# Two token lanes through attention, experts, attention, experts: normalisation moved to ScalarE, statistics behind the sum, one lane's expert sum moved to TensorE

## The chip, the cores and the metric

The kernel runs on the 8 cores of one Trainium2 chip. Each core works on two of the 16 sequences, and no core talks to another. The metric is the device time of the slowest core, in microseconds (us). TensorE, VectorE, ScalarE, GpSimd and SyncE are called PE, DVE, ACT, POOL and SP in the profile.

## The reference, cut to what matters

```python
x = x + _L0_attn_a_ref(_layernorm(x), ...)   # causal, 16 heads of 64; itself returns its input plus its output
x = x + _L0_ffn_ref(_layernorm(x), ...)      # 8 experts of 128x128, the best 2 of each token, weighted
x = x + _L0_attn_b_ref(_layernorm(x), ...)   # 16 heads of 8, biases, scores times exp(-alpha |i-j|)
x = x + _L0_ffn_ref(_layernorm(x), ...)

def _layernorm(x, axis=-1, eps=1e-05):
    m = jnp.mean(x, axis=axis, keepdims=True)
    v = jnp.var(x, axis=axis, keepdims=True)
    return (x - m) / jnp.sqrt(v + eps)

def _L0_ffn_ref(x, Wg, bg, We, be):
    gate = softmax(x @ Wg + bg)              # top 2 kept, divided by their sum
    y = einsum('bsi,eoi->bseo', x, We) + be
    return einsum('bseo,bse->bso', y, gate_sparse)
```

x is (16, 512, 128) in float32. A core holds 512 tokens of each of its sequences as 4 tiles of 128 tokens by 128 features.

## The kernel before

**Lanes and stages.** The two sequences of a core are lane 0 and lane 1. Each lane goes through five stages: attention A (64 units of a head and a query tile), tail A (output product, residual, the first mixture of experts), head B (layer norm, queries, keys and values of the second attention), attention B (64 units) and tail B (output product, residual, the second mixture of experts). A stage is a row of slots; `run` walks through the slots with lane 1 four slots (OFFSET) behind lane 0. Every engine has a program of its own, and each of these programs walks through the same slots, so the order of work on an engine is fixed by the slot numbers at the head of the file: lane 0's piece of a slot comes first, then lane 1's piece of its own slot four lower. Engines wait for each other by semaphores, each counted up to a value. A piece that waits holds up all that stands behind it on its engine.

**The mixture.** Slots are counted from the stage's start; NORM_AT is 6, GATE_AT 11, SCALE_AT 18, and a tail has 24 slots. PE makes eight products of a tile with four experts each (`expert_half`, n = 0 to 7, tile n // 2), into three banks R0 to R2 of the lane. The first four (tiles 0 and 1) are copied to SBUF by ACT (`keep_product`) and weighted and summed on DVE (`mix`, L891, four steps of four instructions, each of them one tile and one expert). The last four (tiles 2 and 3) are weighted by ACT while it copies them out of PSUM (`scale_product`, L698, four instructions of 128x128 for each product) and are summed either on PE by products with the identity matrix into bank O (`sum_scaled`, L1141 the bias, L1143 the sum), or, for tile 2 (POOL_TILE) where POOL_SUMS[stage][lane] is true, on POOL by four additions (`sum_tile`, L455 and L459). Before, POOL_SUMS is true for stage B in both lanes and false in stage A. The gates are transposed on PE (`transpose_gates`, L1150), copied by ACT (`transposed_gates`, L705) and multiplied with the experts' biases on PE (`expert_biases`, L1157). `finish_mix` (DVE, L904) adds bank O to the tiles: after it the lane's stage has its result in `stream`, which is the half `tokens[:, 0]` of a buffer.

**Head B.** DVE takes the statistics of `stream` (`deviations`: L791, L806, L809), POOL raises variance plus eps to the power -1/2 (`inverse_deviation`, L433), DVE subtracts the mean and multiplies (`normalise`, L815, four tiles, into `normed`, which is `tokens[:, 1]`), PE turns the tiles (`transpose_input`, L1111), ACT copies the result (`transposed_input`, L554), PE makes queries and keys (`query_key_b`, L1179), ACT copies them (L571), DVE splits each into a rounded half (L971, a cast) and a rest (L973). When both are split (`halves_ready` at 2), SP and ACT start DMAs that stack the rows for attention B (`stack_rows`, L274; for lane 0 six of the first eight on SP, two on ACT; for lane 1 four and four). The first score product of a lane (L1355) waits for all eight. PE runs 24 products of the identity with itself (`keep_clock`, L1190, CLOCK_TURNS) between lane 1's values and the first scores. POOL also clears the buffer for the values (`pad_values`, L488, L490), which `value_b` (DVE, L979) waits for.

**Head of tail B.** After attention B, DVE divides lane 1's last heads by their sums (`normalise_quad`, L987, L990) while PE runs HEAD_TURNS products of the identity (L1190 again), and then turns lane 1's heads (`turn_heads_b`, L1410); ACT copies them (L679), PE projects them (L1417). In the same slots lane 0 is at its layer norm: L815 on DVE, L1111 on PE, L554 on ACT, L782 on DVE, and the gate's product behind it.

The slot numbers of head B before:

```python
GROUP_AT, KEEP_AT, TURN_AT, NORMALISE_AT = 1, 3, 4, 5
NORMALISE_B_AT = [1, 3]
...
            def head_b(l, k):
                if k == 0:
                    dve.wait_ge(mixed[l], 3)
                    deviations(l, B, 0, stream[l])
                if k == NORMALISE_B_AT[l]:
                    normalise(l, B, 0, stream[l])
```

## Time and profile before

| what | value |
|---|---|
| time, median of 3 runs | 392.34 us (392.33 to 393.12) |
| time of the profiled execution | 392.2 us |
| its span, core 4, the slowest | 390.4 us |
| spans of the 8 cores | 387.9 to 390.4 us |
| busy: PE, DVE, ACT, POOL | 340.7, 247.0, 259.6, 182.7 us |
| attention A of core 4 (first to last mask, L931) | 26.61 to 184.3 us |
| last sum of tail A, lane 0 and lane 1 (L904) | 224.22, 231.05 us |
| first score product of attention B (L1355) | 243.16 us |
| lane 1's heads turned after attention B (L1410) | 360.21 us |
| last sum of tail B, lane 1 (L904) | 387.01 us |

All times inside the execution are microseconds from the first instruction of the core, here core 4's. The span is from the first to the last instruction; the time is taken around the whole launch and is 1.8 us more. A timeline row merges instructions of one form that follow each other: its start, the time from the first one's start to the last one's end, engine, line, operation, output and inputs, sizes and the count; a bracket at its end gives the engine's idle time before it and what ended it. Durations of neighbours overlap, as the engines are pipelined: sixteen instructions in 4.31 us come at a pace of 0.27 us. In the windows PEclk is the granted clock of TensorE as a share of 2.4 GHz.

### The profile page before, as it was taken

How to read it: one execution, taken by the hardware profiler on the slowest of the kernel's cores; microseconds unless marked ns; L12 is line 12 of the kernel's file. 1: busy time of each engine (PE TensorE's matmuls, PEld its weight loads, DVE VectorE, ACT ScalarE, POOL GpSimd, SP SyncE). 2: the span in 40 equal slices, each digit the busy share in tenths (PEclk: the TensorE clock that was granted, in tenths of full speed). 3: DMA queues.
4: the chain of work that ended last, by engine and by line, in shares of the span. 5: the costliest groups of instructions: out<-in, count | busy, mean ns of one | idle time of the engine just before them, and what ended most of it. 6: DMA issues, size and time to landing. Idle time of an engine off the chain costs nothing.

```text
span 390.4 us, 10701 instructions; the slowest of 8 cores (387.9 to 390.4 us)
## 1 busy us (share of the span) xinstructions
PE 340.7 (87%) x3708; PEld 251.1 (64%) x3708; DVE 247.0 (63%) x1001; ACT 259.6 (66%) x700; POOL 182.7 (47%) x293
## 2 busy tenths in 40 slices
PE   0587898899889998899899987899999999998993
PEld 0355665666557665665698875666667666766782
DVE  1676655554555455552047795887878878755797
ACT  1349898999999999996203931476767667572382
POOL 2515333433444444444411040898788878772133
PEclk9999899999999999998999999699999999999999
DMA  6830000000000000000000004615114000000001
GB/s 173 234 42 3 0 3 3 1 2 2 3 1 2 3 3 2 2 0 3 2 0 2 0 3 75 121 26 84 26 30 82 6 2 4 2 2 2 1 3 54
DMA packets 11365, 9.78 MB, mean 25 GB/s; under 512 B 2704, under 2 KB 8752, under 8 KB 11312
## 3 DMA queue, kind: packets, MB, share of 16 engines
q1 hardware_dynamic: 9680, 7.86, 10.0%
q10 hardware_dynamic: 1632, 1.25, 1.5%
q8 instruction: 30, 0.49, 0.5%
q14 instruction: 23, 0.19, 0.2%
HBM read 4.38 MB, written 0.52 MB: 13 GB/s over the span
## 4 chain that ended last, share of the span: by engine, by line
PE 65%; DVE 12%; issue 11%; ACT 5%; DMA 4%; POOL 2%; SPq 1%; DVEq 0%; ACTq 0%; POOLq 0%
PE R L1370 9%; PE O L1322 8%; PE O L1218 7%; PE R L1246 7%; PE R L1265 5%; PE O L1103 5%; PE R L1355 5%; PE O L1104 3%; DMA heads_a<-in 3%; PE O L1105 3%; DVE tokens L891 3%; PE R L1304 3%; PE O L1355 2%; ACT units L618 2%; DVE units L931 2%
## 5 line engine op out<-in xcount | busy, mean ns | idle before, releaser
L473 POOL TENSOR_SCALAR units<-units,inverse_sum 128x128 f32<-128x128 f32 (+3 forms) x128 | 66.4, 532 | 98.7 <-DVE inverse_sum L920 98.5
L482 POOL TENSOR_SCALAR units<-units,max_b 128x512 f32<-128x512 f32 x128 | 86.6, 694 | 29.4 <-DVE max_b L1008 29.2
L931 DVE CUSTOM_DVE_ANT_0 units<-R,causal 128x128 f32<-128x128 f32 (+3 forms) x128 | 57.9, 485 | 62.7 <-issue 30.0
L658 ACT ACTIVATE probs_t<-R 128x512 f32<-128x512 f32 x128 | 68.6, 614 | 41.2 <-PE R L1370 40.8
L618 ACT ACTIVATE units<-units,neg_max 128x128 f32<-128x128 f32 (+3 forms) x128 | 72.6, 574 | 5.5 <-DVE neg_max L931 5.5
L1008 DVE CUSTOM_DVE_ANT_0 units<-R,decay 128x512 f32<-128x512 f32 x86 | 56.5, 686 | 14.4 <-issue 11.6
L1370 PE MATMUL R<-ident,units 64*128 64x64 f32 x1024 | 56.2, 230 | 1.4 <-POOL units L482 0.8
L605 ACT ACTIVATE probs_t<-R 128x128 f32<-128x128 f32 (+3 forms) x128 | 49.4, 444 | 6.2 <-PE R L1265 5.9
L1370 PEld LDWEIGHTS R<-ident,units 64*128 64x128 f32 x1024 | 48.7, 142 | 5.5 <-issue 2.1
L1246 PE MATMUL R<-parts 64*128 64x384 f32 (+3 forms) x384 | 48.9, 349 | 0.6 <-ACT probs_t L605 0.5
L1265 PE MATMUL R<-ident,units 64*128 64x64 f32 x640 | 34.2, 229 | 14.0 <-DVE neg_max L931 10.2
L1265 PEld LDWEIGHTS R<-ident,units 64*128 64x128 f32 x640 | 28.9, 141 | 23.0 <-issue 15.0
L1355 PE MATMUL R<-parts 64*128 64x512 f32 x86 | 40.5, 503 | 2.6 <-DMA parts<-heads_a 0.7
L1218 PE MATMUL O<-probs_t,tokens 128*64 128x512 f32 (+3 forms) x256 | 39.3, 450 | 1.5 <-issue 1.5
L1246 PEld LDWEIGHTS R<-parts 64*128 64x128 f32 x384 | 31.2, 189 | 11.2 <-issue 7.5
L1008 DVE CUSTOM_DVE_ANT_0 units<-O,decay 128x512 f32<-128x512 f32 x42 | 28.8, 686 | 8.6 <-issue 8.6
L1322 PE MATMUL O<-probs_t,heads_a 128*32 128x256 f32 x512 | 31.0, 382 | 1.1 <-DVE tokens L990 1.1
L1218 PEld LDWEIGHTS O<-probs_t,tokens 128*64 128x64 f32 x256 | 18.1, 140 | 20.7 <-issue 17.0
L618 ACT ACTIVATION_READ_ACCUMULATOR units<-units,neg_max 128x1 f32 x128 | 27.0, 211 | 0.0
L433 POOL TENSOR_TENSOR rstd<-var_eps,minus_half 128x4 f32<-128x4 f32 x8 | 8.3, 1040 | 38.7 <-DVE var_eps L809 38.7
L1355 PEld LDWEIGHTS R<-parts 64*128 64x128 f32 x86 | 16.4, 198 | 12.3 <-DVE max_b L1008 7.4
L1322 PEld LDWEIGHTS O<-probs_t,heads_a 128*32 128x32 f32 x512 | 16.0, 109 | 12.1 <-issue 3.4
(146 smaller groups left out, 589.1 us busy)
## 6 DMA issues: line engine op xcount, KB each, us to landing
parts<-heads_a SPq DMA_DIRECT2D x58, 64.0 KB, 2.4
heads_a<-in SPq DMA_DIRECT2D x2, 512.0 KB, 10.8
tokens<-in SPq DMA_DIRECT2D x2, 256.0 KB, 6.0
probs_t<-in ACTq DMA_DIRECT2D x2, 256.0 KB, 6.8
probs_t<-in SPq DMA_DIRECT2D x2, 256.0 KB, 9.5
wo_sb<-in SPq DMA_DIRECT2D x1, 512.0 KB, 13.4
out<-tokens SPq DMA_DIRECT2D x4, 128.0 KB, 1.9
decay<-in SPq DMA_DIRECT2D x1, 448.0 KB, 6.8
```

The source lines that it names most:

```text
L473: nc.gpsimd.tensor_scalar(probs_a[l][:, m % P_SLOTS[A], 0:cols], probs_a[l][:, m % P_SLOTS[A], 0:cols], inverse_sum[l][:, m:m + 1], 1.0, A ...
L482: nc.gpsimd.tensor_scalar(logits_b[l][:, m % P_SLOTS[B], :], logits_b[l][:, m % P_SLOTS[B], :], -1.0, max_b[l][:, m:m + 1], ALU.mult, ALU. ...
L618: nc.scalar.activation(probs_a[l][:, e % P_SLOTS[A], 0:cols], probs_a[l][:, e % P_SLOTS[A], 0:cols], ACT.Exp, scale=-1.0, bias=neg_max[l][ ...
L658: nc.scalar.activation(probs_tb[l][:, t // 2 % PT_SLOTS_B, :, P * (i % 2):P * (i % 2) + P].rearrange("p j (a c) -> p a j c", a=2), turned_ ...
L931: nc.vector.tensor_tensor_reduce(out=probs_a[l][:, n % P_SLOTS[A], 0:cols], in0=scores_bank(l, n)[:, 0:cols], in1=causal[:, SEQ - cols:SEQ ...
L1008: nc.vector.tensor_tensor_reduce(out=logits_b[l][:, e % P_SLOTS[B], :], in0=single_bank(l, e), in1=decay[:, first:first + SEQ], scale=1.0, ...
L1218: mm = nc.tensor.matmul(O[l][DK * hh:DK * hh + DK, P * j:SEQ], v_a[l][:, j, DK * (h % V_HEADS):DK * (h % V_HEADS) + DK], probs_t[l][:, h % ...
L1246: mm = nc.tensor.matmul(scores_bank(l, n)[:, 0:cols], q[rows, slot, queries], k[rows, slot, 0:cols], start=(which == 0), stop=(which == 2))
L1265: mm = nc.tensor.transpose(to[:, half, HALF_P * j:HALF_P * j + HALF_P], of[rows, P * j:P * j + P], ident[rows, rows])
L1322: mm = nc.tensor.matmul(shared_bank[ROW * hh:ROW * hh + ROW, HALF * half:HALF * half + HALF], v_b[l][:, j, QUAD * g + hh:QUAD * g + hh + 2 ...
L1355: nc.tensor.matmul(single_bank(l, n), q_stack[l][rows, g, P * i:P * i + P], k_pad[l][rows, 2 * (g % 2) + hh // 2, :], start=True, stop=Tru ...
L1370: mm = nc.tensor.transpose(to[:, half, HALF_P * j:HALF_P * j + HALF_P], of[rows, P * j:P * j + P], ident[rows, rows])
```

## The change

Seven edits, all in the order or the place of work:

1. `normalise(l, B, 0)` moves from DVE to ACT in both lanes (NORMALISED_BY_ACT). DVE now computes only `shift` = -mean * rstd (128x4, one instruction) and ACT computes Identity(x * rstd + shift) in four instructions of 128x128.
2. `deviations(l, B, 0)` moves on DVE from slot 0 of head B to the last slot of tail A, right behind `finish_mix`.
3. On POOL `inverse_deviation(l, B, 0)` goes ahead of `pad_values(l)`.
4. `transpose_input(l, B, 0)` of lane 0 moves on PE from slot 4 to slot 3.
5. In tail A ACT copies the turned gates ahead of the first scaled product, not behind the second, and PE adds the bias products a slot earlier.
6. POOL_SUMS of stage B, lane 1 becomes false: tile 2 is summed on PE.
7. HEAD_TURNS goes from 16 to 8.

```diff
--- before.py
+++ after.py
@@ -56,7 +56,7 @@
 MIXED_PRODUCTS = 2 * MIX_TILES
 SCALED_PRODUCTS = len(PRODUCTS) - MIXED_PRODUCTS
 POOL_TILE = MIX_TILES
-POOL_SUMS = [[False, False], [True, True]]
+POOL_SUMS = [[False, False], [True, False]]
 POOL_STEPS = 4
 MIXED = EXPERTS * MIX_TILES
 MIX_STEPS = 4
@@ -83,9 +83,11 @@
 PRODUCT_AT = [0, 0, 1, 2, 3, 3, 4, SCALE_GAP + 1]
 HEAD_ORDER = [0, 2, 1, 3]
 CLOCK_TURNS = 24
-HEAD_TURNS = 16
+HEAD_TURNS = 8
 GROUP_AT, KEEP_AT, TURN_AT, NORMALISE_AT = 1, 3, 4, 5
-NORMALISE_B_AT = [1, 3]
+TURN_INPUT_AT = [3, 4]
+NORMALISED_BY_ACT = [(B, 0)]
+NORMALISE_B_AT = [0, 3]
 STACK_AT = [0, 5, 16, 32]
 STACKS = [(r, pair) for r in range(REPS) for pair in range(2)]
 STACKS_BY_ACT = [2, 4]
@@ -177,6 +179,7 @@
         stats, mean_var = sbs("stats", [P, TILES, 6]), sbs("mean_var", [P, TILES, 2])
         var_eps, rstd = sbs("var_eps", [P, TILES]), sbs("rstd", [P, TILES])
 
+        shift = sbs("shift", [P, TILES])
         z, ze = sbs("z", [P, TILES, EXPERTS]), sbs("ze", [P, TILES, EXPERTS])
         gates, gates_t = sbs("gates", [P, TILES, ROW]), sbs("gates_t", [P, P])
         g1, g2, g3 = sbs("g1", [P, TILES, EXPERTS]), sbs("g2", [P, TILES, EXPERTS]), sbs("g3", [P, TILES, EXPERTS])
@@ -235,6 +238,7 @@
         x_loaded, stored = sems("x_loaded"), sems("stored")
 
         ln_step, rstd_ready, normed_ready = sems("ln_step"), sems("rstd_ready"), sems("normed_ready")
+        shift_ready = sems("shift_ready")
         xt_psum, xt_ready, xt_split = sems("xt_psum"), sems("xt_ready"), sems("xt_split")
 
 
@@ -512,9 +516,9 @@
 
             def head_b(l, k):
                 if k == 0:
+                    inverse_deviation(l, B, 0)
+                if k == 1:
                     pad_values(l)
-                if k == 1:
-                    inverse_deviation(l, B, 0)
 
             def tail_b(l, k):
                 if k == 4:
@@ -577,6 +581,14 @@
                 act.wait_ge(keys_zeroed[l], 1)
                 for r, pair in STACKS[-STACKS_BY_ACT[l]:]:
                     stack_rows(act, l, 0, r, pair)
+
+            def normalise(l, stage, j, src):
+
+                if (stage, j) in NORMALISED_BY_ACT:
+                    act.wait_ge(shift_ready[l], NORMALISED_BY_ACT.index((stage, j)) + 1)
+                    for i in range(TILES):
+                        nc.scalar.activation(normed[l][:, i, :], src[:, i, :], ACT.Identity, bias=shift[l][:, i:i + 1],
+                                             scale=rstd[l][:, i:i + 1]).then_inc(normed_ready[l], 1)
 
             def keep_part(l, c):
 
@@ -706,6 +718,8 @@
 
             def mixture(l, stage, k):
 
+                if k == NORM_AT[stage] + 2:
+                    normalise(l, stage, 1, resid[l])
                 if k == NORM_AT[stage] + 4:
                     transposed_input(l, stage, 1)
                 for n, at in enumerate(PRODUCT_AT[:MIXED_PRODUCTS]):
@@ -713,9 +727,11 @@
                         keep_product(l, stage, n)
                 if k == GATE_AT[stage] + 2:
                     exponentials(l, stage)
+                if k == SCALE_AT[stage] and stage == A:
+                    transposed_gates(l, stage)
                 if 0 <= k - SCALE_AT[stage] < SCALED_PRODUCTS:
                     scale_product(l, stage, MIXED_PRODUCTS + k - SCALE_AT[stage])
-                if k == SCALE_AT[stage] + 1:
+                if k == SCALE_AT[stage] + 1 and stage == B:
                     transposed_gates(l, stage)
 
             def head_a(l, k):
@@ -735,6 +751,8 @@
                 mixture(l, A, k)
 
             def head_b(l, k):
+                if k == [2, 3][l]:
+                    normalise(l, B, 0, stream[l])
                 if k == 5:
                     transposed_input(l, B, 0)
                 if k == 7:
@@ -811,6 +829,10 @@
             def normalise(l, stage, j, src):
 
                 dve.wait_ge(rstd_ready[l], nth(stage, 2, j + 1))
+                if (stage, j) in NORMALISED_BY_ACT:
+                    nc.vector.scalar_tensor_tensor(out=shift[l][:, :], in0=mean_var[l][:, :, 0], scalar=-1.0, in1=rstd[l][:, :],
+                                                   op0=ALU.mult, op1=ALU.mult).then_inc(shift_ready[l], 1)
+                    return
                 for i in range(TILES):
                     nc.vector.tensor_scalar(normed[l][:, i, :], src[:, i, :], mean_var[l][:, i, 0:1], rstd[l][:, i:i + 1],
                                             ALU.subtract, ALU.mult).then_inc(normed_ready[l], 1)
@@ -1060,11 +1082,11 @@
                 if k == NORM_AT[A] + 2:
                     normalise(l, A, 1, resid[l])
                 mixture(l, A, k)
-
-            def head_b(l, k):
-                if k == 0:
+                if k == TAIL_SLOTS[A] - 1:
                     dve.wait_ge(mixed[l], 3)
                     deviations(l, B, 0, stream[l])
+
+            def head_b(l, k):
                 if k == NORMALISE_B_AT[l]:
                     normalise(l, B, 0, stream[l])
                 if k == 7:
@@ -1427,7 +1449,7 @@
                         expert_half(l, stage, n)
                 if k == SCALE_AT[stage]:
                     transpose_gates(l, stage)
-                if k == SCALE_AT[stage] + 2:
+                if k == SCALE_AT[stage] + 1 + stage:
                     expert_biases(l, stage)
                 if MIXED_PRODUCTS + k - SCALE_AT[stage] - 2 in summed_products(stage, l):
                     sum_scaled(l, stage, MIXED_PRODUCTS + k - SCALE_AT[stage] - 2)
@@ -1453,7 +1475,7 @@
                 mixture(l, A, k)
 
             def head_b(l, k):
-                if k == 4:
+                if k == TURN_INPUT_AT[l]:
                     transpose_input(l, B, 0)
                 if k == 6:
                     query_key_b(l)
```

Names in the orders below end in the lane's number. **DVE between the variance of lane 1 and lane 0's values, head B, before:**

```order
L809 TENSOR_SCALAR var_eps1<-mean_var1 128x4 [waits ln_step1]
L971 CAST heads_a0<-probs_t0 128x512 [waits qkb_plain0]
L973 TENSOR_TENSOR heads_a0<-probs_t0,heads_a0 128x512 [waits qkb_hi0]
L815 TENSOR_SCALAR tokens1<-tokens1,mean_var1,rstd1 128x128 [waits rstd_ready1]
L815 TENSOR_SCALAR tokens1<-tokens1,mean_var1,rstd1 128x128 x3
L971 CAST heads_a0<-probs_t0 128x512 [waits qkb_plain0]
L973 TENSOR_TENSOR heads_a0<-probs_t0,heads_a0 128x512 [waits qkb_hi0]
L979 TENSOR_TENSOR heads_a0<-O0,bv_bias 128x4x16x8 [waits values_padded0,vb_psum0]
```

and of the change:

```order
L827 TENSOR_SCALAR var_eps1<-mean_var1 128x4 [waits ln_step1]
L993 CAST heads_a0<-probs_t0 128x512 [waits qkb_plain0]
L995 TENSOR_TENSOR heads_a0<-probs_t0,heads_a0 128x512 [waits qkb_hi0]
L833 SCALAR_TENSOR_TENSOR shift1<-mean_var1,rstd1 128x4 [waits rstd_ready1]
L993 CAST heads_a0<-probs_t0 128x512 [waits qkb_plain0]
L995 TENSOR_TENSOR heads_a0<-probs_t0,heads_a0 128x512 [waits qkb_hi0]
L1001 TENSOR_TENSOR heads_a0<-O0,bv_bias 128x4x16x8 [waits values_padded0,vb_psum0]
```

The four instructions L815 between lane 0's two splits have become one of 128x4, and the second split stands behind it.

**POOL from the last sum of tail A to the last power, before:**

```order
L488 MEMSET heads_a0 128x1088 [waits mixed0]
L490 MEMSET heads_a0 128x68 [waits values_zeroed0]
L433 TENSOR_TENSOR rstd0<-var_eps0,minus_half 128x4 [waits ln_step0]
L488 MEMSET heads_a1 128x1088 [waits mixed1]
L490 MEMSET heads_a1 128x68 [waits values_zeroed1]
L433 TENSOR_TENSOR rstd1<-var_eps1,minus_half 128x4 [waits ln_step1]
```

and of the change:

```order
L437 TENSOR_TENSOR rstd0<-var_eps0,minus_half 128x4 [waits ln_step0]
L492 MEMSET heads_a0 128x1088 [waits mixed0]
L494 MEMSET heads_a0 128x68 [waits values_zeroed0]
L437 TENSOR_TENSOR rstd1<-var_eps1,minus_half 128x4 [waits ln_step1]
L492 MEMSET heads_a1 128x1088 [waits mixed1]
L494 MEMSET heads_a1 128x68 [waits values_zeroed1]
```

Each power stands ahead of its own lane's clearing, and lane 1's clearing now follows its power.

**ACT behind the last scaled product of lane 0 in tail A, before:**

```order
L698 ACTIVATE heads_a1<-R1,gates1 128x128 [waits gates_ready1,experts_done1]
L698 ACTIVATE heads_a1<-R1,gates1 128x128 x3
L698 ACTIVATE heads_a1<-R2,gates1 128x128 [waits gates_ready1,experts_done1]
L698 ACTIVATE heads_a1<-R2,gates1 128x128 x3
L705 ACTIVATE gates_t1<-O1 128x128 [waits gt_psum1]
L698 ACTIVATE heads_a1<-R0,gates1 128x128 [waits gates_ready1,experts_done1]
L698 ACTIVATE heads_a1<-R0,gates1 128x128 x3
L698 ACTIVATE heads_a1<-R1,gates1 128x128 [waits gates_ready1,experts_done1]
L698 ACTIVATE heads_a1<-R1,gates1 128x128 x3
L554 ACTIVATE probs_t0<-O0 128x512 [waits xt_psum0]
```

and of the change:

```order
L717 ACTIVATE gates_t1<-O1 128x128 [waits gt_psum1]
L710 ACTIVATE heads_a1<-R1,gates1 128x128 [waits gates_ready1,experts_done1]
L710 ACTIVATE heads_a1<-R1,gates1 128x128 x3
L710 ACTIVATE heads_a1<-R2,gates1 128x128 [waits gates_ready1,experts_done1]
L710 ACTIVATE heads_a1<-R2,gates1 128x128 x3
L710 ACTIVATE heads_a1<-R0,gates1 128x128 [waits gates_ready1,experts_done1]
L710 ACTIVATE heads_a1<-R0,gates1 128x128 x3
L710 ACTIVATE heads_a1<-R1,gates1 128x128 [waits gates_ready1,experts_done1]
L710 ACTIVATE heads_a1<-R1,gates1 128x128 x3
L590 ACTIVATE tokens0<-tokens0,shift0,rstd0 128x128 [waits shift_ready0]
L590 ACTIVATE tokens0<-tokens0,shift0,rstd0 128x128 x3
L558 ACTIVATE probs_t0<-O0 128x512 [waits xt_psum0]
```

The copy of lane 1's gates stands ahead of all four scaled products of that lane, and lane 0's normalisation behind them.

## Rows read from the trace of the kernel before

**Rows 1.** The page: the span
```profile
span 390.4 us, 10701 instructions; the slowest of 8 cores (387.9 to 390.4 us)
```

**Rows 2.** The chain of waits, 215 to 250 us: start, us, engine, tile, line
```profile
233.58 1.12 POOL rstd L433
234.73 1.11 DVE tokens L815 x4
...
236.93 0.70 SPq L274
...
240.54 2.37 DMA parts<-heads_a
```

**Rows 3.** Timeline of PE, 212 to 256 us: start, us, engine, line, operation, count, idle before
```profile
223.01 0.27 PE L1150 MATMUL O<-ident,gates 128*128 128x128 f32 x1
...
223.94 0.48 PE L1103 MATMUL R<-we_hi,parts 128*128 128x512 f32 x1
...
224.72 0.61 PE L1157 MATMUL O<-be_sb,gates_t 128*128 128x128 f32 x4
...
229.19 1.10 PE L1111 MATMUL O<-ident,tokens 128*128 128x128 f32 x4
...
239.69 2.78 PE L1190 MATMUL R<-ident 128*128 128x128 f32 x24
243.16 0.46 PE L1355 MATMUL R<-parts 64*128 64x512 f32 x1 [0.69 <-DMA parts<-heads_a]
```

**Rows 4.** Timeline of DVE, 348 to 391 us
```profile
359.35 1.28 DVE L815 TENSOR_SCALAR tokens<-resid,mean_var,rstd 128x128 f32<-128x128 f32 x4
...
380.95 1.61 DVE L891 SCALAR_TENSOR_TENSOR tokens<-heads_a,gates,tokens 128x128 f32<-128x128 f32 x2
...
383.21 3.70 DVE L891 SCALAR_TENSOR_TENSOR tokens<-heads_a,gates,tokens 128x128 f32<-128x128 f32 x12
387.01 0.62 DVE L904 TENSOR_TENSOR tokens<-tokens,O 128x256 f32<-128x256 f32 x2
```

**Rows 5.** Timeline of ACT, 212 to 256 us
```profile
219.03 4.31 ACT L698 ACTIVATE heads_a<-R,gates 128x128 f32<-128x128 f32 x16
```

**Rows 6.** Timeline of DVE, 212 to 256 us
```profile
224.95 1.13 DVE L891 SCALAR_TENSOR_TENSOR tokens<-heads_a,gates,tokens 128x128 f32<-128x128 f32 x4
...
231.05 0.42 DVE L904 TENSOR_TENSOR tokens<-tokens,O 128x256 f32<-128x256 f32 x1
...
233.41 0.42 DVE L971 CAST heads_a<-probs_t 128x512 fp32r<-128x512 f32 x1
```

**Rows 7.** Timeline of POOL, 212 to 256 us
```profile
225.10 1.00 POOL L488 MEMSET heads_a<- 128x1088 f32 x1 [16.92 <-DVE tokens L904]
...
227.68 1.07 POOL L433 TENSOR_TENSOR rstd<-var_eps,minus_half 128x4 f32<-128x4 f32 x1 [1.30 <-DVE var_eps L809]
```

**Rows 8.** Timeline of ACT, 348 to 391 us
```profile
361.34 0.59 ACT L554 ACTIVATE parts<-O 128x512 fp32r<-128x512 f32 x1
```

**Rows 9.** Timeline of POOL, 348 to 391 us
```profile
358.50 1.28 POOL L444 TENSOR_TENSOR resid<-tokens,bo_sb 128x512 f32<-128x512 f32 x1
...
381.11 2.76 POOL L455 TENSOR_TENSOR heads_a<-heads_a 128x512 f32<-128x512 f32 x3 [0.76 <-ACT heads_a L698]
```

**Rows 10.** Timeline of PE, 348 to 391 us
```profile
358.46 1.91 PE L1190 MATMUL R<-ident 128*128 128x128 f32 x16
360.21 0.60 PE L1410 MATMUL R<-ident,tokens 128*128 128x128 f32 x4
...
381.34 0.91 PE L1157 MATMUL O<-be_sb,gates_t 128*128 128x128 f32 x6 [0.26 <-ACT gates_t L705]
```

**Rows 11.** Windows of core 4: us, busy of PE, PEld, DVE, ACT, POOL; PEclk, DMA, GB/s
```profile
247.00:255.00 8.00, 7.86 (x98) 6.47 (x96) 7.02 (x23) 4.63 (x9) 7.53 (x12) 0.61 0.62 103
...
363.00:377.00 14.00, 14.00 (x74) 11.29 (x73) 11.85 (x59) 7.82 (x22) 1.21 (x2) 1.00 0.01 2
```

**Rows 12.** Windows of core 5: the same columns
```profile
234.00:240.00 6.00, 5.67 (x25) 3.72 (x26) 3.06 (x6) 1.56 (x3) 0.00 (x0) 0.72 0.49 87
```

## The prediction, made before the changed kernel ran

> **What bounds the kernel now.** I read the page first, for the span of the slowest core [rows 1], then the chain of waits around the two places that the change touches, then each engine's timeline there. The page's shares of busy time say little here, since the two attentions fill most of the span and are left alone. Between them and behind them the chain jumps from engine to engine, so one asks at each wait what comes last.
>
> Between the attentions the chain runs through lane 1's power on POOL at 233.58, DVE's normalisation of lane 1 (234.73, 1.11 us), the second split of lane 0's keys behind it, and from 236.93 through six DMA issues of SP, the last at 240.54 with 2.37 us to landing [rows 2]. What the reader is to see: lane 0's DMAs wait for DVE, which was held up by lane 1's work. The first score product of attention B comes at 243.16, 6.23 us after the first issue, released by that DMA [rows 3]. At the very end DVE is last: its mixing instructions of lane 1 run until the last sum at 387.01 [rows 4], and only the result's DMA follows.
>
> **The change between the attentions.**
>
> *Gates copied earlier (ACT).* Sixteen scaled copies ran from 219.03 in 4.31 us, a pace of 0.27 us, eight of lane 0 and eight of lane 1 [rows 5]. PE turns lane 1's gates only at 223.01 to 223.28 [rows 3], and ACT now waits for that before lane 1's first scaled copy: it stands still from about 221.2 to 223.3, then copies the gates (one 128x128 copy, some 0.2 of pace), then scales: the first product is ready at 223.5 + 1.1 = 224.6, the last at 223.5 + 4.3 = 227.8. PE's last expert product of lane 1, before at 223.94 [rows 3], needs the bank of the first, so it starts at 224.65, 0.7 late; the bias products behind it go from 224.72 to 225.4. This edit is a loss of 0.7 us on PE in lane 1. For lane 0 the earlier copy is worth 0.1 at most, as PE is full there, and lane 0's last sum stays where it is.
>
> *Statistics behind the sum, the power ahead of the clearing.* DVE did a mixing step of lane 1 (1.13 us from 224.95 [rows 6]) ahead of the statistics, and POOL's clearing (225.10) was over before the power could start at 227.68 [rows 7]. Without that step the power starts at 226.65 and ends at 227.7. The clearing is moved behind it; its reader, the addition into the values, comes after 235, so it costs nothing there.
>
> *Normalisation on ACT.* DVE pays one instruction of 128x4 instead of about 1.0 (1.11 less overlap) in each lane; its cost is between nothing and the 0.42 of a cast of 512 elements [rows 6], and I take 0.2. ACT is free at 227.8 and has the shift at 227.9: four 128x128 instructions at the pace of rows 5 last until 229.1. Their source is SBUF, not PSUM as in that row. Bounds for the four are 1.1 by that pace and 2.4, four of the 0.59 that a copy of 128x512 takes [rows 8]; I take the lower, which has the size right. Each 0.1 more is 0.1 on PE's last sum of lane 1.
>
> *PE's order.* Lane 1's biases and four sums took 229.19 - 224.72 = 4.47 us [rows 3]. Now three of the four are done at 225.4 + 4.47 - 0.9 = 228.95, then lane 0's tokens are turned, waiting for the last tile until 229.1 and done at 229.35, then the last sum ends at 230.25, with its result at 230.4. DVE has finished mixing by 230.1, so now PE is last: the sum of lane 1 goes from 231.05 [rows 6] to 230.4, a gain of 0.6 only, the gates' wait having eaten the rest.
>
> *Lane 1's power and lane 0's split.* The power of lane 1 goes from 233.58 to 232.95 and ends at 234.05. The first split (233.41 before [rows 6]) is done by then. Then DVE has the shift and, at 234.2, the cast of the second split. But POOL, whose clearing of lane 1 now stands behind the power, starts it at 234.05, for 1.00 us (the row of 225.10 [rows 7]). Do they collide? Two rows bear on it. DVE's mixing at 224.95 ran beside that very clearing in its usual 1.13 [rows 6]. DVE's L815 at 359.35 took 1.28 instead of 1.11 for four: it ran beside POOL's addition from 358.50 to 359.78 [rows 4, 9]. So some DVE instructions with one tensor in SBUF are held by POOL. The cast is of L815's kind, and its 0.42 for 512 elements says that it is a fast form. Bounds are 0 and 0.85 (held until 235.05); I take 0.85. Then the split is done at 235.05 + 0.42 + 0.7 = 236.2, against 236.93: a gain of 0.7. Unheld it is done at 235.4, and PE's 24 identity products (239.69, 2.78 us [rows 3]), which move by 0.6 only with lane 1's tokens, are last, at 241.9: a gain of 1.25.
>
> The Trainium skill, page "SBUF — State Buffer", section "Who interferes with whom", says that a cast in a two-port mode and any GpSimd instruction exclude each other for the whole instruction, while a DVE instruction with two SBUF inputs is held only by one that reads. By it the gain here is 0.7, by the row of 224.95 alone 1.25.
>
> I take 0.7: first score product at 242.45. The 117 us from there to 360.21 [rows 3, 10] are untouched. In it TensorE is for a while at 1.2 GHz (0.61 of 2.4 GHz as the mean of 247 to 255, DVE and POOL busy for 7.02 and 7.53 of 8 us [rows 11]), which the shift leaves.
>
> **The change at the end.**
>
> *HEAD_TURNS.* Sixteen identity products hold PE from 358.46 to 360.21, when lane 1's heads are turned [rows 10]; eight end at 359.35, and the heads, divided on DVE just ahead of L815 (359.35 [rows 4]), are ready at 359.45. That gives 0.7 to lane 1. Lane 0's copy on ACT, at 361.34 behind lane 1's [rows 8], needs the last tile of L815, over at 360.63 [rows 4], and can start at 360.9. All that follows hangs on it, PE being busy for 14.00 of the 14 us from 363 to 377 [rows 11]: a gain of 0.5.
>
> *Lane 1's tile 2 on PE.* POOL's three additions (381.11, 2.76 us [rows 9]) go. DVE paid for them: two mixing instructions at 380.95 took 1.61 us, not 0.6 (four take 1.13 [rows 6]), and twelve at 383.21 took 3.70 [rows 4], not 3.2 (three times 1.13, less 0.1 at each joint); both are 1.5 us together. PE gets two sums more. The same order of lane 1 was priced above in tail A at 4.47 us; from 381.34 [rows 10] it ends at 385.8, result at 386.0, while DVE would be ready at 385.5. So PE is last, and the gain is 387.01 - 386.0 = 1.0.
>
> **Sum.** 0.7 + 0.5 + 1.0 = 2.2 us. The profiled execution took 392.2 us (span 390.4 [rows 1]), which gives 390.0; the median of the runs is 0.14 above it, so the forecast is **390.1 us**.
>
> **Rivals.**
> - *The cast is not held.* Gain 1.25 + 1.5 = 2.75: 389.6. For it: the row of 224.95. Against it: L815. A small further gain is possible if lane 0's earlier turn lets more move up.
> - *Only the end pays.* The slowest core's clock falls between 234 and 242, as core 5's has (0.72 over six microseconds [rows 12], about 3.4 us at 1.2 GHz, so some 1.7 us of PE work more, partly in gaps). Idle time of PE before lane 1's tokens grows a little. The middle gains nothing: 390.8.
> - *The end gives 0.5 instead of 1.5*, because lane 1's sums are late on ACT, or DVE's long instructions had another reason than POOL: 391.1.
> - *Slower: TensorE's clock falls behind attention B.* The eight dropped products filled PE while DVE divides the heads. If PE then drops to 1.2 GHz as long as it did near 247 to 255 (0.61 over 8 us is about 6.2 us at the lower level [rows 11]) inside 363 to 377, where it works without a gap, 6.2 us at half rate do the work of 3.1: a loss of 3.1 against a gain of 2.2, so 393.2. It decides from 4.4 us at the lower level on. Against it: the gap that is opened is 0.15 us.
> - *It doesn't do what it says*, in that ACT's wait for lane 1's gates costs PE more than 0.7 and the end is hidden too: no change, 392.3.
>
> The Trainium skill, page "TensorE: Matmul & The Clock Gate", Part 1, says that the engine's clock follows how busy it has been of late. By that rule dropping filler work speaks against this change; its time would be the 393.2 above.
>
> **Chances.** Forecast 0.45, cast not held 0.22, only the middle lost 0.11, the end short 0.06, no change 0.07, slower 0.09. The measurement of this kernel can tell about 0.2%, 0.8 us, from no change; the first four cases are faster by more, though the worst ends of them touch it. Faster 0.83, same 0.08, slower 0.09. The range holds the first four with their bounds: from 388.9 (nothing held, the end worth DVE's full 1.5, a few tenths more from lane 0) to 391.4.
>
> **What would show it.** Lane 1's sum in tail A at 230.4 and released by PE; the cast behind the shift longer than 0.42, some 1.2; SP's first issue at 236.2; the first score product at 242.45; ACT idle ahead of lane 1's gates' copy; lane 1's heads turned at 358.8 (359.5 less the 0.7 of the middle); at the end DVE waiting for PE for some 0.5 us and four mixing instructions in 1.13 again once POOL is done with lane 0. Wrong would be: a low granted clock in 360 to 377, a first score product later than 243, or DVE still last at the end.

## The result, and the profile after

The changed kernel takes **393.63 us** (median of 20 runs) against 392.36 us for the kernel before in the same comparison, a ratio of 1.0029 with a 95% interval of 1.0017 to 1.0041: slower by 0.3%, where 390.1 us was forecast. Some runs of either kernel were disturbed by a lower clock on one die and take up to 423 us; all ratios here leave those out.

The page of the profiled execution gives the span and, in its second line here, TensorE's granted clock in 40 slices, in tenths:

```profile
span 391.6 us, 10715 instructions; the slowest of 8 cores (387.8 to 391.6 us)
...
PEclk9999899999999999998999996789999999999999
```

The page is core 7's, the slowest. In what follows I show core 4, as before; its span went from 390.4 to 391.1 us. Since lane 0's last sum of tail A comes at 220.7 to 224.4 us on the eight cores, as the start of the kernel varies, all later times are best counted from it. Per core, the first score product of attention B came 18.94 to 19.86 us after that sum before, and now comes 20.54 to 21.84 us after it. The last sum of tail B came 26.8 us after lane 1's turned heads before, and now comes 26.0 us after on five cores and 27.55 us on three.

**Between the attentions.** The chain of waits of core 4, from lane 0's last sum to the first score product (start, us, engine, tile, line):

```profile
222.07 0.83 DVE tokens L926 x3
...
224.61 1.06 POOL rstd L437
...
225.89 1.66 ACT tokens L590 x4
...
227.92 0.91 PE O L1165 x8
228.85 0.83 DVE tokens L926 x3
...
231.38 1.12 POOL rstd L437
...
232.72 1.66 ACT tokens L590 x4
...
234.79 0.61 ACT probs_t L558
...
235.53 3.75 PE R L1201 x4
239.28 1.71 PE O L1206 x8
240.99 2.92 PE R L1212 x24
```

The reader is to see that no DMA is in it any more. Before, the chain went from lane 1's power to lane 0's split and its DMA [rows 2]; now it goes through ScalarE's normalisation of both lanes (L590) and then through TensorE alone: queries and keys in 3.75 us, values in 1.71, identity products in 2.92. VectorE's timeline shows the split:

```profile
228.85 0.42 DVE L926 TENSOR_TENSOR tokens<-tokens,O 128x256 f32<-128x256 f32 x1 [0.86 <-PE O L1165]
...
232.52 0.16 DVE L833 SCALAR_TENSOR_TENSOR shift<-mean_var,rstd 128x4 f32<-128x4 f32 x1 [0.17 <-POOL rstd L437]
232.60 1.12 DVE L993 CAST heads_a<-probs_t 128x512 fp32r<-128x512 f32 x1
```

Lane 1's last sum waits for PE, as forecast, but comes 6.78 us after lane 0's, where it came 6.83 after it before. The cast behind the shift takes 1.12 us in place of 0.42: it is held by the clearing that GpSimd now does at this moment. ScalarE's rows:

```profile
221.18 0.28 ACT L717 ACTIVATE gates_t<-O 128x128 f32<-128x128 f32 x1 [1.85 <-PE O L1172]
...
225.89 1.65 ACT L590 ACTIVATE tokens<-tokens,shift,rstd 128x128 f32<-128x128 f32 x4 [0.30 <-DVE shift L833]
```

ACT waits 1.85 us for lane 1's gates, and the four normalising instructions take 1.65 us. TensorE's rows, which answer to [rows 3]:

```profile
223.34 0.61 PE L1179 MATMUL O<-be_sb,gates_t 128*128 128x128 f32 x4
...
230.49 1.05 PE L1206 MATMUL O<-bv_sb,probs_t 128*128 128x128 f32 x8
233.27 1.49 PE L1133 MATMUL O<-ident,tokens 128*128 128x128 f32 x4 [1.73 <-ACT tokens L590]
235.53 2.04 PE L1201 MATMUL R<-probs_t,bq_sb 128*128 128x512 f32 x2 [0.78 <-ACT probs_t L558]
...
240.78 3.12 PE L1212 MATMUL R<-ident 128*128 128x128 f32 x24
```

The bias products stand 1.27 us behind lane 0's last sum, against 0.50 before. TensorE is idle for 1.73 us ahead of lane 1's tokens, then turns them in 1.49 us of which most is waiting, and waits again. The queries and keys that follow take 2.04 and about 1.9 us; the same two products of lane 0 took 1.10 and 1.02. The windows say why (us, busy time of PE, PEld, DVE, ACT, POOL; then granted clock, DMA share, GB/s):

```profile
232.00:234.00 2.00, 0.66 (x2) 0.28 (x2) 1.80 (x4) 1.28 (x4) 1.82 (x3) 1.00 0.00 0
234.00:236.00 2.00, 1.12 (x3) 0.77 (x4) 1.05 (x2) 0.97 (x2) 0.00 (x0) 0.66 0.07 12
236.00:238.00 2.00, 2.00 (x3) 0.68 (x3) 0.00 (x0) 0.33 (x1) 0.00 (x0) 0.50 0.88 164
238.00:240.00 2.00, 2.00 (x7) 1.26 (x6) 1.12 (x2) 1.04 (x2) 0.00 (x0) 0.50 0.54 86
240.00:242.00 2.00, 2.00 (x14) 2.00 (x14) 1.12 (x2) 0.01 (x1) 0.00 (x0) 0.63 0.00 0
```

From about 234.6 to 241.5 us TensorE runs at 1.2 GHz. Before it fell it had worked 0.66 of 2 us. Before the change this core was at full clock here; four of the eight cores had a fall half as long (about 3.4 us, a mean clock of 0.89 over 228 to 243 us), the other four none. After it all eight have one: seven of them for 6.8 us (a mean of 0.77 or 0.78 over that stretch), core 5 for 3.4 us. Core 5's first score comes at +20.54 us, those of the seven at +21.54 to +21.84.

**At the end.** DVE's rows, which answer to [rows 4]:

```profile
383.91 3.23 DVE L913 SCALAR_TENSOR_TENSOR tokens<-heads_a,gates,tokens 128x128 f32<-128x128 f32 x12
387.78 0.42 DVE L926 TENSOR_TENSOR tokens<-tokens,O 128x256 f32<-128x256 f32 x1 [0.64 <-PE O L1165]
```

The twelve mixing instructions take 3.23 us instead of 3.70, and the last sum waits 0.64 us for PE. That is the forecast. But on this core the whole end is later (TensorE's rows and windows):

```profile
360.21 0.66 PE L1432 MATMUL R<-ident,tokens 128*128 128x128 f32 x4
...
363.23 0.24 PE L1125 MATMUL O<-wg_hi,parts 128*128 128x8 f32 x1 [0.52 <-DVE parts L800]
...
364.77 0.77 PE L1125 MATMUL R<-we_hi,parts 128*128 128x512 f32 x1
...
368.07 0.40 PE L1127 MATMUL R<-we_hi,parts 128*128 128x512 f32 x1
```

```profile
362.00:364.00 2.00, 1.48 (x14) 1.31 (x13) 1.61 (x7) 0.36 (x1) 0.00 (x0) 1.00 0.00 0
364.00:366.00 2.00, 2.00 (x10) 1.81 (x10) 1.59 (x12) 0.00 (x0) 0.54 (x1) 0.59 0.00 0
366.00:368.00 2.00, 2.00 (x6) 1.58 (x6) 1.51 (x8) 0.88 (x2) 0.48 (x1) 0.56 0.02 4
368.00:370.00 2.00, 2.00 (x13) 1.63 (x12) 0.75 (x4) 1.81 (x5) 0.00 (x0) 1.00 0.00 0
```

The product at 364.77 takes 0.77 us, the one at 368.07 takes 0.40: the clock is at half for 3.4 us, inside the stretch where TensorE has no gap. Ahead of that stretch TensorE now waits 0.52 us for DVE's split of lane 0's tokens, which comes only 0.25 us sooner behind the first score than before, while lane 1's heads turn 0.7 us sooner (the gap that this edit opens had been put at 0.15 us). Cores 1, 3 and 4 have this fall, none had it before.

### The profile page after: what moved, and what is told of

Read it like the earlier page. It is cut to its first block, busy times and chain, and to the rows that moved or that the text cites. A ratio compares the mean times of both kernels' runs of the same rounds, so it can differ in the third digit from the quotient of the medians.

```text
span 391.6 us, 10715 instructions; the slowest of 8 cores (387.8 to 391.6 us)
## 1 busy us (share of the span) xinstructions
PE 344.6 (88%) x3716; PEld 253.8 (65%) x3716; DVE 244.5 (62%) x995; ACT 262.9 (67%) x708; POOL 179.6 (46%) x289
## 4 chain that ended last, share of the span: by engine, by line
PE 68%; issue 10%; DVE 8%; ACT 7%; DMA 3%; POOL 1%; SPq 0%; DVEq 0%; ACTq 0%; POOLq 0%
PE R L1392 8%; PE O L1344 7%; PE O L1240 7%; PE R L1268 6%; PE R L1287 5%; PE O L1125 5%; PE R L1377 5%; DMA heads_a<-in 3%; PE O L1126 3%; PE O L1127 3%; PE R L1326 3%; PE O L1377 2%; PE O L1165 2%; ACT units L630 2%; DVE units L953 2%
## 5 line engine op out<-in xcount | busy, mean ns | idle before, releaser
L1240 PEld LDWEIGHTS O<-probs_t,tokens 128*64 128x64 f32 x256 | 18.1, 140 | 20.7 <-issue 16.5
```

The source lines that it names most:

```text
L1240: mm = nc.tensor.matmul(O[l][DK * hh:DK * hh + DK, P * j:SEQ], v_a[l][:, j, DK * (h % V_HEADS):DK * (h % V_HEADS) + DK], probs_t[l][:, h % ...
```

## The experiments

Theories at the start: **C**, the clock: the change opens idle time on TensorE, ahead of lane 1's tokens and behind attention B, and the clock that falls there costs more than the change saves. **W**, the waits: ScalarE's slower instructions and its wait for the gates cost the time by themselves. Later C was split into **G** (the length of the idle time decides) and **N** (the place of the normalisation on ScalarE does).

All fourteen kernels at a glance; the counts of cores are of one profiled execution each. "Score" is the first score product after lane 0's last sum of tail A, lowest to highest of the eight cores of the profiled execution; "late" counts cores whose score is more than 0.5 us behind the lowest time this order of work reaches at full clock (for the changed kernel and e1 that of e2, 18.84; e5 has all its cores below full clock there, at 0.84 to 0.92 in the mean of 224 to 245 us); "end" is the last sum of lane 1 after its turned heads on a core at full clock; "fallen" counts cores below full clock between 358 and 376 us. The ratio is to the kernel before, timed on the same chip.

| kernel | median us | ratio (95%) | score, us | late | end, us | fallen |
|---|---|---|---|---|---|---|
| before | 392.36 | 1 | 18.94 to 19.86 | 4 | 26.8 | 0 |
| changed | 393.63 | 1.0029 (1.0017 to 1.0041) | 20.54 to 21.84 | 8 | 26.0 | 3 |
| e1 changed, HEAD_TURNS 16 | 393.46 | 1.0032 (1.0014 to 1.0049) | 20.25 to 21.57 | 8 | 25.6 | 0 |
| e2 changed, 14 products | 390.39 | 0.9961 (0.9946 to 0.9975) | 18.84 to 20.54 | 2 | 26.0 | 0 |
| e3 before, sum on PE | 391.30 | 0.9979 (0.9964 to 0.9993) | 18.93 to 19.86 | 5 | 25.9 | 0 |
| e4 before, HEAD_TURNS 8 | 392.24 | 1.0007 (0.9993 to 1.0021) | 18.91 to 19.73 | 2 | 27.2 | 1 |
| e5 changed, normalised on DVE | 393.41 | 1.0037 (1.0021 to 1.0053) | 20.68 to 22.10 | 8 | 26.3 | 1 |
| e6 changed, clearing first | 392.86 | 1.0025 (1.0010 to 1.0040) | 18.84 to 21.74 | 7 | 26.0 | 1 |
| e7 changed, old gates and turn | 393.68 | 1.0039 (1.0025 to 1.0053) | 18.26 to 21.24 | 6 | 26.0 | 4 |
| e8 combined | 390.45 | 0.9956 (0.9943 to 0.9968) | 18.25 to 18.29 | 0 | 25.6 | 0 |
| e9 before, sum on PE, 10 products | 390.88 | 0.9962 (0.9946 to 0.9979) | 18.74 to 19.04 | 0 | 25.9 | 3 |
| e10 changed, 5 products | 392.53 | 1.0002 (0.9980 to 1.0024) | 18.84 to 21.84 | 5 | 26.0 | 5 |
| e11 e2 with HEAD_TURNS 16 | 390.96 | 0.9966 (0.9953 to 0.9980) | 18.84 to 20.54 | 3 | 25.6 | 0 |
| e12 combined, CLOCK_TURNS 20 | 390.10 | 0.9946 (0.9925 to 0.9967) | 17.82 to 19.51 | 3 | 25.6 | 0 |

### The clock behind attention B: e1, and e4

```diff
-HEAD_TURNS = 8
+HEAD_TURNS = 16
```

> The changed kernel with HEAD_TURNS back at 16. Theory C (the clock): behind attention B three of eight cores fell to 1.2 GHz for about 3.3 us, because the eight dropped products left TensorE less busy; with sixteen no core is below 1.00 of granted clock between 355 and 385, the stretch from lane 1's turned heads to the last sum is 26.0 us on every core, and the time is 393.0 to 393.6 (the fall saved on the slowest cores, 0.65 us of products paid on all). Theory W (the waits: ScalarE's slower normalisation and its wait for the gates, no clock): the eight products only cost, 394.2.

The profile is as C has it, no core below full clock there, but for the end, which is 25.6 us on all eight where 26.0 was expected. The time, 1.0032, is the changed kernel's within the intervals. W's further loss of 0.65 us did not come, and the fall on three cores was not what made the kernel slower: e1 is without it and still slower than before. The eight products cost less than forecast: without them lane 1's heads turn 0.72 us earlier, but the end behind them is 0.44 longer (26.0 instead of 25.56 us), because lane 0's tokens, normalised by DVE, come when they came before. Net 0.28 us, where 0.5 had been put.

That the eight products are what prevents the fall is not shown by this profile alone. In the profiles of the changed kernel, e5, e6, e7 and e10 the cores that fall behind attention B are in each case those with the latest first score, and e1 has none later than +21.57 us. Over the runs behind the ratios the fall does look rarer with them: a core's mean clock is 0.971 or less on 34 of 120 cores in the changed kernel and on 4 of 80 in e1.

The opposite edit, HEAD_TURNS 8 in the kernel before:

> The kernel before with one edit alone: HEAD_TURNS 8. Theory C: some cores fall to 1.2 GHz around 364 us and lose 1.5 us there, others gain 0.65; the slowest core is mostly one of the first, so 392.3 to 393.2. Theory W: 0.65 faster, 391.7, with no fall.

Ratio 1.0007: no difference that can be measured. One core of eight (core 2) fell, and its end is 28.5 us instead of 27.2:

```profile
361.00:363.00 2.00, 2.00 (x13) 1.76 (x13) 1.62 (x11) 0.00 (x0) 0.03 (x1) 0.78 0.00 0
363.00:365.00 2.00, 2.00 (x6) 1.53 (x5) 1.35 (x7) 1.19 (x2) 1.00 (x1) 0.50 0.01 4
```

C has falls there, and one core has one, but not mostly the slowest; W's gain of 0.65 us would be a ratio of 0.998 and lies outside the interval.

### Filling the idle time ahead of lane 1's tokens: e2, e10

```diff
                 if k == TURN_INPUT_AT[l]:
+                    if l == LANES[-1]:
+                        keep_clock(duo[2][:, 0, :], 14)
                     transpose_input(l, B, 0)
```

> The changed kernel with 14 more products of the identity on TensorE between lane 0's values and lane 1's tokens in head B, where it now idles for 1.73 us. Theory C: the clock stays at 2.4 GHz between the attentions on most cores, the first score product comes 19.0 to 19.3 us after lane 0's last sum of tail A (21.8 on core 4 of the changed kernel, 18.9 before), and the time falls by about 2 us to 391.6. Theory W: nothing is gained, 393.6 or a little more, the first score still beyond 21 us.

Fourteen products of the identity with itself, useless work of 1.69 us, make the changed kernel 2.7 us faster (0.9961 against 1.0029 of 392.36 us), more than C expected, and faster than the kernel before. TensorE's rows on core 1:

```profile
232.97 1.69 PE L1212 MATMUL R<-ident 128*128 128x128 f32 x14
...
237.12 1.10 PE L1201 MATMUL R<-probs_t,bq_sb 128*128 128x512 f32 x2 [0.78 <-ACT probs_t L558]
...
239.80 2.78 PE L1212 MATMUL R<-ident 128*128 128x128 f32 x24
242.51 0.49 PE L1377 MATMUL R<-parts 64*128 64x512 f32 x1
```

The identity products at 232.97 end as lane 1's first tokens come; queries take 1.10 us, the 24 products 2.78, and the first score stands 18.84 us behind lane 0's last sum. Six cores look like this; two still fell, later and for 3.4 us (20.54). The other runs bear the profile out: a core's mean clock is 0.986 or more on none of the 200 cores in the runs of the changed kernel and e1, on 32 of 80 in e2, and on 85 of 264 in the kernel before beside them. W is out for the larger part of the loss: the filler delays nothing and adds nothing, and all of ScalarE's waits are still there.

The dose, with 5 in place of 14:

> The changed kernel with 5 instead of 14 identity products ahead of lane 1's turn: idle time there about 1.15 us, as in the kernel before. Theory G: some cores fall, some don't, first scores between +18.9 and +21.6; time between those of 14 (390.4) and 0 (393.6), about 392.

Three cores are at 18.84 to 18.85, five at 21.76 to 21.84, none between; the time lies between those of 14 and 0. So with less idle time fewer cores fell, but those that did lost as much as without the products. The two that fell in e2 lost less; whether that is due to the longer filler or to when they fell is not shown.

### The sum of lane 1's tile 2 alone: e3

```diff
-POOL_SUMS = [[False, False], [True, True]]
+POOL_SUMS = [[False, False], [True, False]]
```

> The kernel before with one edit alone: lane 1's tile 2 of the second mixture is summed on TensorE. Both theories: the end, from lane 1's turned heads to the last sum, goes from 26.8 to 26.0 us, time 391.5. If the DVE instructions were long for another reason than GpSimd's, it stays at 392.3 or gets slower.

The end goes from 26.8 to 25.9 us, the time to 0.9979: this edit is worth 0.8 to 0.9 us, 1.0 had been put. e1 is e3 with all edits between the attentions and nothing else, so these cost 1.0032 - 0.9979 = 0.5%, 2.1 us. (The end of e1 is 0.3 us shorter than that of e3 besides, 25.6 against 25.9, which none of these edits was meant to do; no run explains it.)

### Which edit opens the idle time: e5, e6, e7

Normalisation back on DVE, all else as changed:

```diff
-NORMALISED_BY_ACT = [(B, 0)]
+NORMALISED_BY_ACT = []
```

> The changed kernel with the normalisation of head B back on VectorE, all else as changed (NORMALISED_BY_ACT empty). Theory G (the gap: the clock falls because TensorE is done with lane 0's values earlier against lane 1's tokens, whatever engine normalises): the idle time ahead of lane 1's tokens is 1.7 us or more, the clock still falls on most cores, the first score comes at +20.5 to +21.5 us, time 393 to 393.6. Theory N (ScalarE's slow normalisation, 1.65 us for four, is to blame): the first score is back at +19 to +19.8, time 391.7.

All eight cores are late (20.7 to 22.1 us), the ratio 1.0037. TensorE's row ahead of lane 1's tokens on core 4:

```profile
235.14 1.05 PE L1133 MATMUL O<-ident,tokens 128*128 128x128 f32 x4 [2.92 <-DVE tokens L837]
```

It is idle for 2.92 us. The normalisation on DVE comes later still: lane 0's now delays DVE's mixing, so that lane 1's last sum stands at +7.39 us, and lane 1's takes 1.57 us beside the clearing behind the power. So N falls in its strict form: the clock falls without ScalarE's normalisation too. But this run puts other delays in the place of ScalarE's, so it doesn't clear ScalarE of its part. (The kernel keeps the other new places; what moving the normalisation alone would do was not tried.)

Lane 1's clearing ahead of its power again:

```diff
-                if k == 0:
+                if k == l:
                     inverse_deviation(l, B, 0)
-                if k == 1:
+                if k == 1 - l:
                     pad_values(l)
```

> The changed kernel with lane 1's clearing on GpSimd back ahead of its power. Both theories: the cast behind the shift takes 0.42 us again instead of 1.12, the first DMA issue comes 0.7 us earlier (+11.7 after lane 0's last sum), and the time does not change (393.6), since the products of TensorE and their clock set the first score, not the DMA. If it got faster by 0.7 the DMA would be what binds.

The cast takes 0.42 us:

```profile
232.66 0.16 DVE L833 SCALAR_TENSOR_TENSOR shift<-mean_var,rstd 128x4 f32<-128x4 f32 x1 [0.17 <-POOL rstd L437]
232.74 0.42 DVE L993 CAST heads_a<-probs_t 128x512 fp32r<-128x512 f32 x1
```

The first DMA issue comes at +11.70 instead of +12.40 us, on all cores, and seven cores are still late. The ratio, 1.0025, is not distinguishable from the changed kernel's. The collision was real, 0.7 us long, and hidden.

The gates' copy, the bias products and lane 0's turn back at their old places:

```diff
-TURN_INPUT_AT = [3, 4]
+TURN_INPUT_AT = [4, 4]
...
-                if k == SCALE_AT[stage] and stage == A:
-                    transposed_gates(l, stage)
...
-                if k == SCALE_AT[stage] + 1 and stage == B:
+                if k == SCALE_AT[stage] + 1:
                     transposed_gates(l, stage)
...
-                if k == SCALE_AT[stage] + 1 + stage:
+                if k == SCALE_AT[stage] + 2:
                     expert_biases(l, stage)
```

> The changed kernel with the copy of the gates, the bias products and lane 0's turn back at their old places. Theory G: lane 1's last sum comes 0.8 us earlier (+6.0 instead of +6.8), so do lane 1's tokens, the idle time of TensorE ahead of them shrinks from 1.7 to 0.9 us, the clock stays up on most cores, the first score comes at +18.2 to +18.8 and the time is 390.5. Theory N: the first score moves by the same 0.8 but the clock falls as in the changed kernel: +20.9, 392.8.

The first half came: lane 1's last sum stands at +6.01 instead of +6.78 us, so these edits did cost 0.77, and two cores reach a first score at +18.26. But six cores are late, four of them at 21.2, and the time is 393.68, above what either theory expected. TensorE still waits in front of lane 1's tokens, on core 3:

```profile
233.00 1.63 PE L1131 MATMUL O<-ident,tokens 128*128 128x128 f32 x4 [1.14 <-ACT tokens L590]
```

1.14 us of idle time and 1.63 us for a turn that is mostly waiting. That the idle time itself is no longer than before the change (1.22 us) and the clock falls on six cores all the same is a miss of G in its simple form. The length of one gap does not decide. The turn behind it has grown from 1.10 to 1.63 us, as it waits for ScalarE's instructions, and 0.78 us of idle time follow it in both kernels. That all of this thin work together brings the clock down fits the rows, but it was not tested by itself.

### A combined kernel, and what is in it: e8, e9, e11, e12

e8 has the old places of e7, the clearing of e6, 7 identity products ahead of lane 1's turn and HEAD_TURNS 16:

> The old places of the last run, lane 1's clearing ahead of its power, 7 identity products ahead of lane 1's turn and HEAD_TURNS 16, with normalisation on ScalarE, early statistics and lane 1's sum on TensorE kept. No fall of the clock ahead of the first score or behind attention B on any core; first score at +18.2, end 25.6 us after lane 1's turned heads; time 389.6 to 390.2, under both kernels.

The first score is at +18.25 to +18.29 on all eight cores, the ratio 0.9956, the median of 390.45 us a little above the expected range. One core fell once, near 353 us, and was 1.8 us late at the heads; it is the slowest of that execution.

Whether the new order is worth anything once the clock is held is asked by giving the filler to the kernel before:

> The kernel before with lane 1's tile 2 summed on TensorE and 10 identity products ahead of lane 1's turn in head B; none of the changed order. If the clock is the whole story, no core falls ahead of the first score, which comes at +18.9 on all; time 390.9, 0.4 under the run with the sum alone, since half of its cores fell for 0.7 us. If the changed order is worth something once the clock is held, this is 0.4 to 0.6 slower than the combined kernel (390.45).

0.9962, with overlapping intervals: no core late ahead of the first score, but three fell behind attention B, though HEAD_TURNS was 16: the eight products are no guard there. Against e3 (0.9979), too, the intervals overlap, so in the old order the filler's worth is not shown. The new order's worth of 0.5 us in the first score does not show beyond the interval of the time.

> The changed kernel with the 14 products in head B and HEAD_TURNS 16. The clock held in both, this is 0.3 us slower than the same with 8 (390.4), as lane 1's heads turn 0.72 later and the end is 0.44 shorter: 390.7. If the eight products still guard the clock behind attention B, it is as fast or faster: 390.4 or less.

0.9966, the same as e2 within the intervals; the ends are 25.6 us at full clock on all cores, and three are late in the middle, two in e2. The two settings of HEAD_TURNS cannot be told apart by time.

> The combined kernel with CLOCK_TURNS 20 instead of 24, so four products less between lane 1's values and the first score. If these products set the first score (the DMA would allow +17.4), it comes at +17.8 and the time falls by 0.4 to 390.0; if the clock falls sooner for the four products missing, the time rises to 391 or more.

e12 is the fastest measured, 390.10 us and 0.9946, though its interval overlaps those of e8 and e2. The first score comes at +17.82 on five cores, so the identity products in front of it were what it waited for; on three it comes at 19.4 to 19.5, with the clock down. Both halves of the expectation are in one kernel.

## Why the prediction was wrong

**The step that failed** stands at the end of the part between the attentions, in the term of 0.7 us that puts the first score at 242.45 with all of TensorE's products at full clock. There were two errors in it. The products of TensorE ahead of the first score were moved 0.6 us earlier with lane 1's tokens; in fact lane 1's turned tokens were ready for ScalarE's copy at +12.72 us after lane 0's last sum, against +12.04 before, 0.7 later: lane 1's sum and its power gained 0.05 us instead of the 0.6 forecast, and from the end of that power to the copy it takes 2.29 us instead of 1.56, over the shift and ScalarE's four instructions, where the prediction had replaced DVE's 1.11 us at no cost. At full clock this alone would have left the first score where it was (+18.84 in e2, +18.94 before): no gain in the middle. And the clock then fell on all cores, which took the score to +20.5 to +21.8. The two can be told apart: with the clock held on six cores, in e2, the kernel is 0.39% faster than before, 1.5 us where 2.2 was forecast; the changed kernel, without the filler, is 2.7 us slower than that. The rival "only the end pays" had the mechanism and the place, taken from core 5; it was priced as the loss of the middle's gain of 0.7, and it cost up to 2.9 us, since the fall is mostly one of 6.8 us in which TensorE is what all wait for: queries, keys, values and 24 identity products at half rate.

Point by point, by the prediction's own steps:

- *Gates copied earlier*: right. ACT waited 1.85 us, PE's biases stood 0.77 late, 0.7 had been put; e7 measured 0.77.
- *Normalisation on ACT*: mis-sized. The lower bound of 1.1 us for four was taken; they took 1.65, inside the bounds of 1.1 and 2.4. This is twice on the path, once ahead of PE's last sum of lane 1, once ahead of lane 1's tokens.
- *PE's order*: the sum of lane 1 was forecast 0.6 earlier and came 0.05 earlier, by that same term.
- *The cast held by the clearing*: right in kind and size (1.12 us against 0.42; e6 undoes it), but it was not on the path, as the first score waited for TensorE and not for the DMA.
- *HEAD_TURNS*: 0.28 instead of 0.5. The heads turned 0.72 earlier as said, lane 0's tokens followed less.
- *Lane 1's tile 2 on PE*: right, 0.9 instead of 1.0, with DVE waiting 0.64 us for PE at the end.
- *The slower rival*, the clock behind attention B: it happened on three of eight cores, for 3.4 us at the lower level and 1.55 us of loss, half of what was priced. It was not what decided, as e1 shows: that its time of 393.2 lies near the measured 393.63 is luck.

The trace of before held the warning. Four of its eight cores had the short fall ahead of the first score, at idle times of 1.22 and 0.78 us around a turn of 1.10; I used one of them for a rival with a chance of 0.11 and looked for its price only on the slowest core, which had none.

The Trainium skill, page "SBUF — State Buffer", section "Who interferes with whom", gave the held cast, and the run agrees: 1.12 us, and 0.42 once the clearing is elsewhere. Its page "TensorE: Matmul & The Clock Gate", Part 1, says that the clock follows recent activity, and the runs agree: full clock behind 14 identity products on six of eight cores, on none without them. The page "VectorE: DVE Perf Modes", section on the TRN2 errata, says that ScalarE pays a fixed extra latency for each instruction that reads SBUF. Its figures (224 cycles against 172 at 1.2 GHz) would give 0.17 us for four as an estimate; the traces show 1.65 us for four that read SBUF against about 1.1 for four that read PSUM, 0.5 more, so here the measurement decides. The instructions differ in function and bias too, and which part does it was not tried.

What stays open: why some cores fall and others don't at the same order of work. Cores run the same instructions at the same offsets (lane 1's sum at +6.77 to +6.78 us on all eight) and still differ, so the order of work does not settle it alone. Open too is which of the edits between the attentions brings the fall to all cores: taking back the normalisation (e5), the clearing (e6) or the gates and lane 0's turn (e7) leaves six to eight cores late each time, and the early statistics were not taken back.

## What to carry to other kernels

Before moving work off an engine, ask what TensorE does meanwhile: a latency chain between two dense stages is where its clock fell here, and a fall just ahead of serial TensorE work cost more than the waits that were removed. Look for it on all cores of the trace, not on the slowest: a fall that half the cores show is one that a small change can give to all. And with such a chain try first the cheapest experiment, a few useless products in the idle time; here they were worth 2.7 us in the new order. In the old order, where only half of the cores fell and for 3.4 us, their worth did not show in the time (e9 against e3).

## What the runs showed of the hardware that was not expected

- With five identity products ahead of the tokens, first scores are at 18.84 to 18.85 us on three cores and 21.76 to 21.84 on five, and nothing between. In the other runs some cores fall for 3.4 us instead of 6.8 and stand between the two, as at 20.54 in e2.
- ScalarE's normalising instructions of 128x128, from SBUF with a bias and a scale for each partition, start every 0.39 us (1.65 for four, from the first start to the last end), against 0.27 us for scaled copies out of PSUM of the same size.
- A cast of VectorE of 0.42 us was stretched to 1.12 beside GpSimd's clearing of 1.00 us, while the mixing instructions ran beside the same clearing unhindered [rows 6, 7].
